# Selective scan of a perceiver block: delta*u kept in PSUM, all driven states on VectorE, and the terms of y turned and summed one by one

**Profile.** One profiled execution on the slowest core, in us unless ns is written; L12 is line 12 of the kernel. 1 busy time (PEld: TensorE's weight loads), 2 busy tenths in 40 slices (PEclk: granted clock), 3 DMA queues, 4 the chain that ended last, 5 costly groups with the idle time before them and its releaser, 6 DMA issues.

```text
span 116.6 us, 1813 instructions; the slowest of 8 cores (109.0 to 116.6 us)
## 1 busy us (share of the span) xinstructions
PE 105.5 (91%) x667; PEld 87.6 (75%) x669; DVE 69.1 (59%) x153; ACT 56.0 (48%) x125; POOL 36.3 (31%) x33
## 2 busy tenths in 40 slices
PE   5979904999899999999999999989999999999990
PEld 2449804999799999999798747735879974799990
DVE  0324289368999977866434554286999504482551
ACT  4200734178329589767960010298985211472430
POOL 1000087913999200000000260998764400000000
PEclk9999975578888888888888888888888888888887
DMA  3799989999986000000000000000000000000001
GB/s 72 147 318 294 237 275 369 329 287 318 334 265 272 11 0 0 0 6 0 0 0 0 0 0 0 0 6 0 0 0 0 0 0 0 0 6 0 0 0 48
DMA packets 4314, 10.47 MB, mean 90 GB/s; under 512 B 721, under 2 KB 1618, under 8 KB 3794
## 3 DMA queue, kind: packets, MB, share of 16 engines
q1 hardware_dynamic: 4306, 10.36, 28.9%
HBM read 10.23 MB, written 0.13 MB: 89 GB/s over the span
## 4 chain that ended last, share of the span: by engine, by line
PE 77%; DMA 8%; DVE 6%; SPq 4%; issue 1%; ACT 1%
PE ps L374 21%; DMA ctxT_raw<-in_ctxT 8%; PE ps L639 8%; PE ps L576 7%; PE ps L381 6%; PE ps L366 5%; PE ps L585 5%; PE ps L367 4%; PE ps L448 4%; PE ps L555 4%; PE ps L488 4%; SPq L268 4%; DVE qk_lo L886 3%; PE ps L664 2%; PE ps L410 2%; PE ps L451 2%
## 5 line engine op out<-in xcount | busy, mean ns | idle before, releaser
L381 PE MATMUL ps<-idle 128*128 128x512 bf16 x37 | 13.0, 495 | 1.5 <-DVE idle L847 1.2
L698 ACT ACTIVATE probs<-ps,neg_max 128x257 f32<-128x257 f32 x16 | 7.7, 487 | 10.0 <-DVE neg_max L898 9.9
L374 PE MATMUL ps<-ctxT_hi,qk_hi 128*128 128x258 f32 x32 | 8.3, 346 | 4.4 <-DVE qk_lo L886 4.4
L324 POOL TENSOR_SCALAR w<-w_raw,sign 128x2048 fp32r<-128x2048 f32 x1 | 2.0, 1970 | 27.8 <-DVE w_raw L942 27.8
L924 DVE SCALAR_TENSOR_TENSOR zT<-last_probs,rows,ps 128x256 f32<-128x256 f32 x16 | 6.9, 473 | 6.1 <-PE ps L374 6.1
L288 POOL TENSOR_TENSOR ctxT_lo<-ctxT_raw,ctxT_hi 128x516 fp32r<-128x516 f32 x4 | 5.1, 1283 | 14.8 <-DVE ctxT_hi L894 14.8
L374 PEld LDWEIGHTS ps<-ctxT_hi,qk_hi 128*128 128x128 f32 x32 | 6.0, 234 | 4.9 <-DVE qk_lo L886 4.6
L381 PEld LDWEIGHTS ps<-idle 128*128 128x128 bf16 x39 | 4.4, 118 | 6.5 <-issue 5.1
L639 PE MATMUL ps<-h,w 128*128 128x256 f32 x64 | 9.0, 305 | 0.0
L639 PEld LDWEIGHTS ps<-h,w 128*128 128x128 f32 x64 | 8.7, 219 | 0.2 <-DVE h L1051 0.2
L576 PE MATMUL ps<-driven,tri_b 128*128 128x256 f32 x32 | 8.8, 437 | 0.0
(11 more groups left out here) (145 smaller groups left out, 258.8 us busy)
## 6 DMA issues: line engine op xcount, KB each, us to landing
ctxT_raw<-in_ctxT SPq DMA_DIRECT2D x4, 258.0 KB, 9.7
wq<-in_wq SPq DMA_DIRECT2D x2, 512.0 KB, 5.6
wkT<-in_wk SPq DMA_DIRECT2D x2, 512.0 KB, 8.4
ctx_raw<-in_ctx SPq DMA_DIRECT2D x4, 256.0 KB, 10.9
wv<-in_wv SPq DMA_DIRECT2D x1, 1024.0 KB, 14.1
wo<-in_wo SPq DMA_DIRECT2D x1, 1024.0 KB, 16.2
k<-in_k SPq DMA_DIRECT2D x1, 1024.0 KB, 16.2
a_rows<-in_a_rows SPq DMA_DIRECT2D x1, 1024.0 KB, 7.7
```

The source lines that it names most:

```text
L374: last = pe.matmul(dst, lhs[i](k), rhs[j](k), start=(n == 0), stop=(n == 5))
L381: pe.matmul(bank(b), idle[:, 0:P], idle[:], start=True, stop=True)
L698: last = act.activation(probs[u % PB][:, gi, 0:SK], bank(2 * (u % 2) + gi, SK), ACT.Exp, bias=neg_max[:, u % PB, gi:gi + 1], accum_out=row ...
```

**Old kernel.**

| what | us |
|---|---|
| time, median of 3 executions | 117.42 (110.57, 117.42, 117.97) |
| span of the profiled execution, slowest core (core 2) | 116.6 |
| spans of cores 0, 1, 4, 5 and their granted TensorE clock | 110.0, 109.5, 109.0, 109.2 at 0.953 to 0.964 |
| spans of cores 2, 3, 6, 7 and their granted TensorE clock | 116.6, 115.5, 115.8, 116.2 at 0.814 to 0.825 |
| busy in the span: TensorE, VectorE, ScalarE, GpSimd | 105.5, 69.1, 56.0, 36.3 |

**Computes.**

```python
def selective_scan(u, delta, A, B, C, D):
    dA = jnp.einsum('bld,dn->bldn', delta, A)
    dB_u = jnp.einsum('bld,bld,bln->bldn', delta, u, B)
    dA_shift = jnp.concatenate([dA[:, 1:], jnp.zeros_like(dA[:, :1])], axis=1)
    dA_cumsum = jnp.exp(jnp.flip(jnp.cumsum(jnp.flip(dA_shift, axis=1), axis=1), axis=1))
    xs = jnp.cumsum(dB_u * dA_cumsum, axis=1) / (dA_cumsum + 1e-12)
    y = jnp.einsum('bldn,bln->bld', xs, C)
    return y + u * D
...
x_dbl = jnp.einsum('bld,de->ble', x, W_x)              # x: layernormed rows, 256 channels
delta = jax.nn.softplus(jnp.einsum('blr,rd->bld', x_dbl[..., :64], W_dt) + b_dt)
y = selective_scan(x, delta, A, B, C, D)                # 16 states
return jnp.einsum('bld,de->ble', y, W_out) + b_out
```

**Patch.** The product delta*u is made by VectorE, into the free half of PSUM bank 7, instead of by GpSimd into SBUF. VectorE makes the driven states of all four chunks and reads delta*u from PSUM; GpSimd makes none, and adds no pairs of terms. VectorE's order is: driven 0 and 1, terms 0, driven 2 and 3, terms 1, 2 and 3. TensorE does the sums of chunk 0 between the decay logs of chunks 1 and 2, where they stood behind both. Each of the 16 terms is turned by itself in TensorE's transpose mode and accumulated in one PSUM bank. There are four inverse buffers and no wait for one.

```diff
--- before.py
+++ after.py
...
@@ -170,11 +170,13 @@
         aT = sb("aT", [P, DC, NS])
 
         a_rows, diag = in_ctx_raw([("a_rows", [P, 2, DC, NCH, P], F32), ("diag", [P, DC, NS - 2 * NCH, P], F32)])
+        _, inv_w2, inv_w3 = in_ctx_raw([("a_rows_kept", [P, 2, DC, NCH, P], F32)]
+                                       + [(n, [P, DC, NCH, P], F32) for n in ("inv2", "inv3")])
         wc = sb("wc", [P, DC, D])
         dw = sb("dw", [P, DC, D])
 
-        x1, x1b, xn2, sp, delta, du, xn2T, rT, tri_b = in_ctx(
-            [(n, [P, D], F32) for n in ("x1", "x1b", "xn2", "sp", "delta", "du")]
+        x1, x1b, xn2, sp, delta, xn2T, rT, tri_b = in_ctx(
+            [(n, [P, D], F32) for n in ("x1", "x1b", "xn2", "sp", "delta")]
             + [(n, [P, DC, P], F32) for n in ("xn2T", "rT")] + [("tri_b", [P, NS, P], F32)])
         r_rows = sb("r_rows", [P, D])
         bc = sb("bc", [P, 2 * NS])
@@ -184,8 +186,7 @@
         driven = in_qk_lo([(f"driven{c}", [P, DC, NCH, P], F32) for c in range(CH)])
         terms = in_wv([(f"terms{c}", [P, NCH, D], F32) for c in (0, 1)]) \
             + in_wo([(f"terms{c}", [P, NCH, D], F32) for c in (2, 3)])
-        inv_w = [inv_w0, inv_w1]
-        parts_of_y = in_probs([(f"part{c}", [P, 2, D], F32) for c in range(CH - 1)])
+        inv_w = [inv_w0, inv_w1, inv_w2, inv_w3]
         yT = sb("yT", [P, DC, P])
 
 
@@ -228,6 +229,10 @@
 
             half, j = divmod(pair, PAIRS // 2)
             return (VALUES_BANK[half * (1 + j // 2)], (j % 2 if half else j) * P)
+
+        def driving():
+
+            return bank(7, D, D)
 
         def unit(u):
 
@@ -336,8 +341,6 @@
             pool.wait_ge(sig["tri_in"], 16)
             pool.wait_ge(sig["bc_ready"], 1)
             masked_b(0)
-            pool.wait_ge(sig["delta_ready"], 1)
-            pool.tensor_tensor(du[:], delta[:], xn2[:], ALU.mult).then_inc(sig["du_ready"], 1)
             for c in range(1, CH):
                 masked_b(c)
 
@@ -345,19 +348,6 @@
             pool.wait_ge(sig["rows_ready"], 1)
             pool.tensor_tensor(w[CH - 1][:], a_rows[:, 1], spread(r_rows[:].rearrange("p (c d) -> p c d", c=DC), 2, NCH),
                                ALU.mult).then_inc(sig["last_logs"], 1)
-            pool.wait_ge(sig["du_ready"], 1)
-
-            du_wide = spread(du[:].rearrange("p (c d) -> p c d", c=DC), 2, NCH)
-            pool.wait_ge(sig["w_ready"], 4)
-            pool.tensor_tensor(driven[2][:, 0], w[2][:, 0], du_wide[:, 0], ALU.mult).then_inc(sig["driven_pool"], 1)
-            pool.wait_ge(sig["w_ready"], 5)
-            pool.tensor_tensor(driven[3][:], w[3][:], du_wide, ALU.mult).then_inc(sig["driven_pool"], 1)
-            for c in range(1, CH - 1):
-
-                pool.wait_ge(sig["terms_ready"], c + 1)
-                pool.wait_ge(sig["term_ready"], (NCH - 1) * (c + 1))
-                pool.tensor_tensor(parts_of_y[c][:], terms[c][:, 0:2], terms[c][:, 2:4], ALU.add) \
-                    .then_inc(sig["part_pool"], 1)
 
         @block.tensor
         def _(pe):
@@ -537,7 +527,7 @@
             two(bank(7, D), lambda k: xn2T[:, k, :], lambda k: dw[:, k, :], stop=False)
 
             pe.wait_ge(sig["x1b_ready"], 1)
-            pe.matmul(bank(7, D), ident, x1b[:], start=False, stop=False)
+            pe.matmul(bank(7, D), ident, x1b[:], start=False, stop=False).then_inc(sig["skip_summed"], 1)
             keep_awake(WARM[4], 1)
 
             pe.wait_ge(sig["tri_in"], 16)
@@ -559,10 +549,7 @@
             def numerators(c):
 
                 pe.wait_ge(sig["tri_b_ready"], c + 1)
-                if c < 3:
-                    pe.wait_ge(sig["driven_dve"], c + 1)
-                if c >= 2:
-                    pe.wait_ge(sig["driven_pool"], c - 1)
+                pe.wait_ge(sig["driven_ready"], c + 1)
                 for i in range(2):
                     half = 2 * c + i
                     if half >= len(NUM_BANK):
@@ -579,35 +566,29 @@
 
             pe.wait_ge(sig["diag_ready"], DC)
             pe.wait_ge(sig["rT_ready"], 1)
-            def turn_and_add(part, first=False, end=False):
-
-                for c in range(DC):
-                    last = pe.matmul(bank(c, P), part[:, c * P:(c + 1) * P], ident, start=first, stop=end)
+            def turn_and_add(c, n):
+
+                if n < NCH - 1:
+                    pe.wait_ge(sig["term_ready"], (NCH - 1) * c + n + 1)
+                else:
+                    pe.wait_ge(sig["terms_ready"], c + 1)
+                first, end = c == 0 and n == 0, c == CH - 1 and n == NCH - 1
+                for k in range(DC):
+                    last = pe.matmul(bank(0, P, k * P), terms[c][:, n, k * P:(k + 1) * P], ident,
+                                     start=first and k == 0, stop=end, is_transpose=True, skip_group_check=True)
                 return last
 
             decay_logs(1)
+            numerators(0)
             decay_logs(2)
-            numerators(0)
             numerators(1)
             numerators(2)
-
-            pe.wait_ge(sig["part_dve"], 1)
-            for i in range(2):
-                turn_and_add(parts_of_y[0][:, i, :], first=(i == 0))
+            for n in range(NCH):
+                turn_and_add(0, n)
             numerators(3)
-            pe.wait_ge(sig["part_pool"], 1)
-            for i in range(2):
-                turn_and_add(parts_of_y[1][:, i, :])
-            for n in range(NCH):
-                if n == 2:
-                    pe.wait_ge(sig["part_pool"], 2)
-                    for i in range(2):
-                        turn_and_add(parts_of_y[2][:, i, :])
-                if n < NCH - 1:
-                    pe.wait_ge(sig["term_ready"], (NCH - 1) * (CH - 1) + n + 1)
-                else:
-                    pe.wait_ge(sig["terms_ready"], CH)
-                last = turn_and_add(terms[CH - 1][:, n, :], end=(n == NCH - 1))
+            for c in range(1, CH):
+                for n in range(NCH):
+                    last = turn_and_add(c, n)
             last.then_inc(sig["y_turned"], 1)
             keep_awake(WARM[5], 2)
             pe.wait_ge(sig["yT_ready"], 1)
@@ -791,9 +772,7 @@
             def logs(c):
 
                 act.wait_ge(sig["w_ready"], c + 2)
-                if c >= 2:
-                    act.wait_ge(sig["terms_ready"], c - 1)
-                act.activation(flat(inv_w[c % 2]), flat(w[c]), ACT.Ln, bias=eps[:, 1:2]).then_inc(sig["l_ready"], 1)
+                act.activation(flat(inv_w[c]), flat(w[c]), ACT.Ln, bias=eps[:, 1:2]).then_inc(sig["l_ready"], 1)
 
             def inverses(c):
 
@@ -801,7 +780,7 @@
                 halves = 2 if c == CH - 1 else 1
                 n = NCH // halves
                 for i in range(halves):
-                    some = inv_w[c % 2][:, :, i * n:(i + 1) * n, :]
+                    some = inv_w[c][:, :, i * n:(i + 1) * n, :]
                     act.activation(some, some, ACT.Exp, scale=-1.0).then_inc(sig["inv_w_ready"], 1)
 
             act.wait_ge(sig["r_summed"], 1)
@@ -818,7 +797,7 @@
                 logs(c)
                 inverses(c)
             act.wait_ge(sig["y_turned"], 1)
-            act.copy(yT[:], ps[:, 0:DC, 0:P]).then_inc(sig["yT_ready"], 1)
+            act.copy(yT[:].rearrange("p c n -> p (c n)"), bank(0, D)).then_inc(sig["yT_ready"], 1)
             inverse_deviation(2)
 
             act.wait_ge(sig["xn3_turned"], 1)
@@ -989,6 +968,9 @@
             dve.tensor_copy(bc[:], bank(5, 2 * NS)).then_inc(sig["bc_ready"], 1)
             dve.wait_ge(sig["sp_ln"], 1)
             dve.tensor_tensor(delta[:], bank(6, D), sp[:], ALU.max).then_inc(sig["delta_ready"], 1)
+            dve.wait_ge(sig["delta_ready"], 1)
+            dve.wait_ge(sig["skip_summed"], 1)
+            dve.tensor_tensor(driving(), delta[:], xn2[:], ALU.mult).then_inc(sig["du_ready"], 1)
 
             dve.wait_ge(sig["a_rows_ready"], 1)
             dve.wait_ge(sig["rows_summed"], 1)
@@ -998,13 +980,12 @@
             dve.tensor_copy(r_rows[:], bank(1, D)).then_inc(sig["rows_ready"], 1)
 
 
-            du_wide = spread(du[:].rearrange("p (c d) -> p c d", c=DC), 2, NCH)
-            dve.wait_ge(sig["du_ready"], 1)
-            for c in range(2):
+            du_wide = spread(driving().rearrange("p (c d) -> p c d", c=DC), 2, NCH)
+
+            def driven_states(c):
+
                 dve.wait_ge(sig["w_ready"], c + 2)
-                dve.tensor_tensor(driven[c][:], w[c][:], du_wide, ALU.mult).then_inc(sig["driven_dve"], 1)
-            dve.wait_ge(sig["w_ready"], 4)
-            dve.tensor_tensor(driven[2][:, 1], w[2][:, 1], du_wide[:, 1], ALU.mult).then_inc(sig["driven_dve"], 1)
+                dve.tensor_tensor(driven[c][:], w[c][:], du_wide, ALU.mult).then_inc(sig["driven_ready"], 1)
 
             def term(c, n):
 
@@ -1014,22 +995,26 @@
                 dve.scalar_tensor_tensor(
                     terms[c][:, n, :].rearrange("p (c d) -> p c d", c=DC),
```

(28 more changed lines are left out.)

**Outcome.** The edit saved 1.5% of the run time.

The changed kernel took 109.02 and 109.72 us with TensorE at its higher clock (a mean grant of at least 0.95 on every core), where the kernel before took 110.57 and 110.75; the ratio is 0.985, with a 95% interval of 0.980 to 0.989. The change is a small gain. Over four executions each, the medians are 113.54 us after and 114.09 us before: in half the executions of either kernel some cores were granted about 0.82 of the clock and the time was near 117.5 us. All that follows compares cores at the higher clock.

A forecast was written before the change was run, and what follows sets the result against it. The scan was taken as a four-engine loop with TensorE's tail. Core 0's steps summed to 87.7 us against 90.15 (2.4 gained), core 2's to 93.8 against 94.85 (1.0); 116.2 us was expected, range 107.8 to 117.5.

The forecast's parts named there:

- the level of the time: Whole kernel: 116.2 us expected if the slowest cores again hold the lower clock, 108.2 us if all hold the higher.
- its own sum for that clock: Core 2, lower clock: last sums 88.5 to 90.6 us, 24 transposes for 3.2, end 93.8 against 94.85: 1.0 us gained.
- The forecast for the higher clock: Whole kernel with all cores at the higher clock: 110.57 less 2.4, or 108.2 us.
- The likeliest outcome named: Whole kernel faster by over 2%, chance 0.47; within 2% had 0.43 and slower 0.10.
- The size of the gain at the higher clock: Scan on core 0: last turn done at 87.7 us against 90.15, 2.4 us gained, expected to last through the kernel.
- A driven product: VectorE's product of 1024 elements with an operand in PSUM: 1.2 us each, four of them 4.8 us.
- The turning: TensorE's turns of y: ten parts (40 instructions) become sixteen terms (32); 24 transposes behind the last sums take 3.2 us.
- The order: TensorE's sums of chunk 0 ahead of the logs of chunk 2: a cost, delaying ScalarE by about 1.9 us.
- The risk that was named: Strongest way to a slower time: reordered logs starve VectorE, TensorE's new pauses cost it clock for microseconds; then about 119.5 us.

**Why the prediction was partly wrong.**

All times here are of one stage: from the start of delta on VectorE to the start of yT, ScalarE's copy of the turned y. In between, for each of four chunks of states, TensorE forms the logs of the decays, ScalarE their exponential, VectorE the driven product (decays times delta*u) and, from TensorE's sums of it, the terms of y. TensorE turns and adds these. Cores are compared at the higher clock.

**The main cause.** The gain comes from the end of the stage: sixteen terms turned singly in TensorE's transpose mode instead of pairs added on VectorE and GpSimd and turned by matmuls. In the whole change the turning ends 0.49 us behind the last term instead of 1.82, which is 1.33 of the 1.42 us gained; the last term itself comes only 0.09 us earlier (18.19 us from the start of delta against 18.28). With single turns in transpose mode as the only change the stage fell from 20.14 to 18.15 us. With delta*u in PSUM, all products on VectorE in their new places and four inverse buffers as well, but TensorE's old order, it fell further to 17.08 us. The new order, with the sums of chunk 0 ahead of the decay logs of chunk 2, gave 1.64 us of that back, to 18.72 us. So a change with 3.06 us of gain in it (20.14 less 17.08) shows 1.42.

| the kernel | stage, us | step, us |
|---|---|---|
| before | 20.14 | |
| single turns in transpose mode alone | 18.15 | -1.99 |
| with the products on VectorE, delta*u in PSUM, four inverse buffers | 17.08 | -1.07 |
| with the sums of chunk 0 ahead of the logs of chunk 2 (the whole change) | 18.72 | +1.64 |

**The step that failed first: the level of the time.** The prediction took the profile before, in which four cores were granted about 0.82 of the clock, for the likeliest case and named 116.2 us. That is 1.2 us below 117.42, while its own sum for that clock gives 1.0, and no term accounts for the rest. The changed kernel took 109.02, 109.72, 117.36 and 117.76 us, with a median of 113.54, and the kernel before has a median of 114.09 over four. The lower clock came in two of four executions of either kernel, so the profile's level was no likelier than the other. 116.2 us therefore says nothing of the change: it is above the later median of the kernel before. The range, 107.8 to 117.5 us, held the median because it spanned both levels, and not because the sum was right. The forecast for the higher clock, 108.2 us, is the one that can be judged; 109.02 and 109.72 us came. The likeliest outcome named was faster by over 2%, and the ratio was 0.985.

**The size of the gain at the higher clock: 2.4 us forecast, 1.42 measured.** The forecast gain had two parts: the last term 1.0 us earlier (87.3 against 88.33 us), and 1.4 us less of turning behind it. The second came, with 1.33 us. The first did not: the last term came 0.09 us earlier. The loop that leads to it, from chunk 0's products through the logs of chunk 2 to the last products and terms, ran in the order forecast, but the sum left waits out of it. Counted from the end of chunk 0's decays, on core 0:

| step | forecast, us | measured, us |
|---|---|---|
| logs of chunk 2 ready | 4.75 | 5.16 |
| driven 3 ready | 9.05 | 9.44 |
| last term ready | 13.95 | 14.66 |
| last turn done | 14.35 | 15.15 |

Of the 0.80 us missed here, 0.41 are in the first leg and 0.09 behind the last term. The forecast joined busy times end to end, while the chain has 0.14 us from the end of a driven product to the matmul behind it, and takes 1.97 us for the first eight instructions after a pause where eight in a row take 1.73. Another 0.32 us came between driven 3 and the last term: VectorE waited 0.28 us for ScalarE's inverse of chunk 2, a wait that the forecast did not count. And 0.23 us more lie ahead of the end of chunk 0's decays: the forecast gave the product delta*u, now on VectorE, no time. Both its factors are in SBUF, it took 1.21 us beside GpSimd, and the first decay product started 1.59 us after the start of delta instead of 1.34. Together with the 0.80 us that is the missing microsecond.

**What of the sum held.** A driven product (1024 elements a row, one operand in PSUM) was sized at 1.2 us from products of half the size that read PSUM, and took 1.22. Its cause is shown too: with delta*u in SBUF the product beside GpSimd's took 3.33 us and the stage grew by 2.10 us. The Trainium skill, in SBUF — State Buffer, section Who interferes with whom, says that a VectorE instruction with two SBUF inputs contends with a GpSimd instruction that reads SBUF, and one with at most one SBUF input, outside the two-port modes, does not. Both halves agree with this trace: 3.33 against 1.22 us.

The turning was sized by counting instructions: 40 to 32, and 32 to 24 behind the last sums. These took 4.01 us before and 2.98 us after. With the same single turns by matmul instead of transpose mode the stage was 22.01 us, longer than before, so single turns gain nothing without the mode. Whether the mode gains nearly all of it without them was not run; an estimate from the trace with the pairs kept puts pairs turned in transpose mode at about 18.8 us in the new order.

The order, the sums of chunk 0 ahead of the logs of chunk 2, was named as a cost, of about 1.9 us of delay to ScalarE. ScalarE waited 2.15 us. With the order undone the last term came 2.26 us earlier and the stage was 1.64 us shorter, since TensorE's turning then set the end. The delay was in the sum, and the sum still came out as a gain because the other parts are larger; what it would be worth to leave the order alone was not asked.

**The buffers.** The prediction gave the two further inverse buffers no part. With two buffers again and the waits that go with them the stage stayed at 18.72 us.

**The risk that was named: TensorE's pauses cost it clock.** It did not come in the changed kernel. On core 0 the granted clock was 1.00 in all of the scan, with pauses of at most 0.80 us. It did come with delta*u in SBUF, where TensorE paused 2.90 us for chunk 0's driven product: on core 3 its eight matmuls then took 2.72 us and the logs of chunk 2 behind them 2.66, where on core 4, after the same pause but at full clock, they took 1.97 and 1.73. The stage was 22.52 us instead of 20.82. Windows of core 3 of that kernel (from and to, length, busy time and instructions of TensorE, of its weight loads, of VectorE, ScalarE and GpSimd, granted clock, DMA):

```profile
72.00:76.00 4.00, 2.30 (x8) 1.95 (x9) 3.57 (x4) 1.17 (x2) 0.48 (x1) 0.85 0.00 0
76.00:80.00 4.00, 4.00 (x12) 2.26 (x11) 0.88 (x2) 0.89 (x1) 0.00 (x0) 0.73 0.00 0
80.00:84.00 4.00, 3.26 (x19) 2.61 (x17) 3.08 (x4) 4.00 (x5) 0.00 (x0) 1.00 0.00 0
```

The granted clock is 0.85 on average in the stretch in which the pause ends and 0.73 in the next, and full again after. Read a microsecond at a time it is 0.50 from 75 to 78 us. 1.00 is the level of 2.4 GHz and 0.50 that of 1.2 GHz.

**What stays open.** How the 1.07 us divide between the products' engine and place in the order, delta*u in PSUM and the inverse buffers in the old order was not measured: only the buffers and PSUM were undone, and in the new order. Pairs turned in transpose mode were not run. The forecast of 1.0 us gained at the lower clock has no profile of the changed kernel to be read against; the times there, 117.36 and 117.76 us against 117.42 and 117.97, do not show it.

**What to carry to other kernels.**

When a change has several parts, price each one against the path by itself: here the best kernel is the change without its reordering, with a stage of 17.08 us against 18.72 (108.33 to 108.58 us in all, against 109.02 and 109.72 for the whole change at another time). Before moving work ahead on an in-order engine, ask who waits for what it is moved past: the decay logs fed ScalarE, VectorE and all that followed, and the early sums fed terms that had time. To turn float32 tiles that are to be summed, try transpose mode and let PSUM add (24 instructions in 2.98 us here, against 48 in 5.36 by matmul); and put an operand that VectorE reads again and again into PSUM if GpSimd is busy at the time (1.22 us here, against 3.33).

**What the runs showed of the hardware that was not expected.**

A VectorE product with both operands in SBUF did not share with GpSimd but waited for it. With delta*u in SBUF, the product of 1024 elements started 0.10 us behind GpSimd's, which ended at 74.42 us, and took 3.33 us: 2.24 us until GpSimd's was done, and 1.09 us more, about what it takes alone (1.22). GpSimd's own time was unchanged (2.34 us). In the kernel before, core 0, VectorE's product came first, and it was GpSimd's of the same size that took longer:

```profile
74.23 3.35 POOL L346 TENSOR_TENSOR decay<-a_rows,r_rows 128x1024 f32<-128x1024 f32 x1
```

VectorE's first driven product there ended at 75.35 us, 1.12 us after this start, and 3.35 less 1.12 is 2.23 us, about what GpSimd's takes alone.

A pause of 2.90 us on TensorE was followed by the lower clock on some cores and not on others of one execution: of the cores that were otherwise at full clock, cores 2 and 3 fell to 0.50 for some microseconds and had a stage of 22.44 and 22.52 us, while cores 4 and 5, after the same pause, stayed at 1.00 and had one of 20.82 and 20.83. So the pause alone does not decide it.

Transposes accumulate in PSUM: sixteen float32 terms were summed in one bank by transpose mode, with only the first marked as the start.
